# Cross-attention: the sums of exponentials over two key chunks are added on GpSimd and VectorE before the product with ones

**Profile.** How to read it: one execution, slowest core, us unless ns; L and a number is a source line. 1 busy time by engine, 2 the same in 40 slices (tenths; PEclk the granted TensorE clock), 3 DMA queues, 4 the chain that set the end, 5 groups by cost and what they waited for, 6 DMA issues and landing times. The chain is left out here.

```text
span 1967.6 us, 39960 instructions
## 1 busy us (share of the span) xinstructions
PE 1763.2 (90%) x13928; PEld 1455.0 (74%) x13928; DVE 1118.2 (57%) x2281; ACT 666.0 (34%) x1417; POOL 400.1 (20%) x618
## 2 busy tenths in 40 slices
PE   2798888898888899589999999999959999999998
PEld 2587677777776777567777777777648889898896
DVE  4565566666666654447777777777643333323333
ACT  4343344343344442234354354354332111111111
POOL 1222233333233331212122122122100000000000
PEclk7798999999999998789999999999879999999999
DMA  4001111111111110453454454454251101101010
GB/s 148 8 18 39 39 38 38 47 53 47 40 38 38 38 28 27 134 137 101 117 149 103 119 143 107 123 135 112 62 172 66 43 21 43 42 22 43 21 43 22
DMA packets 164434, 135.96 MB, mean 69 GB/s; under 512 B 64576, under 2 KB 134400, under 8 KB 164352
## 3 DMA queue, kind: packets, MB, share of 16 engines
q1 hardware_dynamic: 164352, 135.02, 25.0%
HBM read 56.78 MB, written 27.33 MB: 43 GB/s over the span
## 5 line engine op out<-in xcount | busy, mean ns | idle before, releaser
L92 PE MATMUL f_bank<-f_xt_hi,f_w 128*128 128x256 f32 x1024 | 292.3, 285 | 1.8 <-DVE f_xt_lo L1980 1.8
L94 PE MATMUL f_bank<-f_xt_hi,f_w 128*128 128x256 f32 x1024 | 290.3, 284 | 0.0
L93 PE MATMUL f_bank<-f_xt_lo,f_w 128*128 128x256 f32 x1024 | 288.6, 282 | 0.0
L1990 DVE TENSOR_SCALAR f_hq<-f_bank,f_b 128x256 fp8e4<-128x256 f32 x128 | 61.8, 483 | 253.0 <-ACT f_hq L1946 252.0
L92 PEld LDWEIGHTS f_bank<-f_xt_hi,f_w 128*128 128x128 f32 x1024 | 193.9, 189 | 3.9 <-issue 2.1
L1946 ACT ACTIVATE f_hq<-f_bank,f_b 128x256 fp8e4<-128x256 f32 x128 | 60.5, 473 | 402.7 <-PE f_bank L94 402.7
L93 PEld LDWEIGHTS f_bank<-f_xt_lo,f_w 128*128 128x128 f32 x1024 | 194.6, 190 | 0.4
L94 PEld LDWEIGHTS f_bank<-f_xt_hi,f_w 128*128 128x128 f32 x1024 | 192.6, 188 | 0.0
L1622 DVE TENSOR_REDUCE c_mx<-c_bank 128x2 f32<-128x512 f32 x256 | 165.2, 686 | 35.9 <-PE c_bank L1372 35.9
L1537 ACT ACTIVATE c_pt<-c_bank 128x512 f32<-128x512 f32 x256 | 132.2, 614 | 90.3 <-PE c_bank L1389 90.3
L1637 DVE RECIPROCAL c_rec<-c_bank 128x256 f32<-128x256 f32 x64 | 112.5, 1758 | 54.1 <-PE c_bank L1405 52.5
(11 more groups left out here) (222 smaller groups left out, 4292.1 us busy)
## 6 DMA issues: line engine op xcount, KB each, us to landing
c_kst<-c_k_hi SPq DMA_DIRECT2D x128, 128.0 KB, 2.4
c_qst<-c_q_hi SPq DMA_DIRECT2D x128, 128.0 KB, 3.4
d_xt<-in_xt SPq DMA_DIRECT2D x16, 518.0 KB, 4.6
d_xn<-in_x SPq DMA_DIRECT2D x16, 512.0 KB, 3.4
x_scratch<-d_x SPq DMA_DIRECT2D x16, 512.0 KB, 3.2
c_xr<-x_scratch SPq DMA_DIRECT2D x16, 512.0 KB, 5.4
c_kst<-c_k_lo SPq DMA_DIRECT2D x64, 128.0 KB, 2.4
c_qst<-c_q_lo SPq DMA_DIRECT2D x64, 128.0 KB, 3.3
```

Of the source, the lines that this page charges most:

```text
L92: pe.matmul(out, lhi, rhi, start=first, stop=False)
L93: pe.matmul(out, lhi, rlo, start=False, stop=False)
L94: return pe.matmul(out, llo, rhi, start=False, stop=last)
L1990: dve.tensor_scalar(hq[:, par, m, :], bank[j % 4][:, L:2 * L], b1[:, m:m + 1], 0.0, ALU.add, ALU.max, saturate=False)\
```

**Timings so far.**

| | before |
|---|---|
| median of 3 runs | 1973.94 us (1966.79 to 1975.92) |
| the profiled execution's own time | 1970.26 us |
| its span | 1967.6 us |
| TensorE busy, 900 to 1300 us of the span | 97.4, 97.0, 97.0 and 97.7 us of each 100 |
| VectorE busy there | 74.2, 74.4, 77.0 and 75.7 us |
| ScalarE busy there | 45.0, 41.3, 42.8 and 46.0 us |
| GpSimd busy there | 21.7, 21.5, 23.4 and 24.9 us |
| granted TensorE clock there | 1.00 |

**Reference program.**

```python
scores = jnp.einsum('bhqd,bhkd->bhqk', qh, kh) * scale
attn = jax.nn.softmax(scores, axis=-1)
out = jnp.einsum('bhqk,bhkd->bhqd', attn, vh)
concat = out.transpose(0, 2, 1, 3).reshape(B, LQ, D_MODEL)
return concat @ Wo + bo
```

**Patch.** For each head the two key chunks of the exponentials are added into one of five slots of `key_sum`: heads 0, 1 and 2 of each group of four on GpSimd, ahead of the rest of its work for the batch, and head 3 on VectorE, ahead of the normalization of the group before. A slot is written again once the product that read it is done. The product with ones takes the sum in one matmul per head where it took two; it waits for the sums. `bv_rows`, used once at the start, shares its memory with `key_sum`.

```diff
--- before.py
+++ after.py
@@ -1114,6 +1114,7 @@
     STACK, FULL = 3 * DH, 3 * DH + 2
     SCALE = float(DH) ** -0.5
     SLOTS = 2 * GH
+    SUMS = GH + 1
     ctx = ExitStack()
     with ctx:
         def sb(name, shape, dt=F32):
@@ -1136,7 +1137,6 @@
         bq = sb("bq", [P, GROUPS])
         bk = sb("bk", [P, GROUPS])
         bv = sb("bv", [P, KT])
-        bv_rows = sb("bv_rows", [P, KT, P])
         bo = sb("bo", [P, D])
         xr = [sb(f"xr{i}", [P, NC, D]) for i in range(2)]
         cx = [sb(f"cx{i}", [P, CT, L]) for i in range(2)]
@@ -1158,6 +1158,8 @@
         m_lo = sb("m_lo", [H2, L], F32R)
         pt = sb("pt", [P, SLOTS, NC * L])
         rec = sb("rec", [P, L])
+        key_sum = sb("key_sum", [P, SUMS, L])
+        bv_rows = key_sum[:, 0:KT * P // L, :].rearrange("p s (k n) -> p (s k) n", n=P)
         o = sb("o", [P, GROUPS, L])
         o_hi = sb("o_hi", [P, KT, L], F32R)
         o_lo = sb("o_lo", [P, KT, L], F32R)
@@ -1192,12 +1194,14 @@
         maxes = sig("maxes", H2)
         m_los = sig("m_los", 1)
         recs = sig("recs", GROUPS)
+        sums_v = sig("sums_v", GROUPS)
         outs = sig("outs", GROUPS)
         y_s = sig("y", 3 * NC)
         x2_s = sig("x2", NC)
         cx_los = sig("cx_los", 1)
         o_los = sig("o_los", GROUPS)
         x_bo = sig("x_bo", NC)
+        sums_p = sig("sums_p", (GH - 1) * GROUPS)
         rss = sig("rss", 2 * NC)
 
         xr_in = [sem(f"xr_in{i}") for i in range(2)]
@@ -1231,6 +1235,15 @@
 
             eng.sem_inc(carried, 1)
 
+
+        def sum_keys(eng, b, h, done):
+
+            if h < SUMS:
+                after(eng, pv_mm, b, back=1)
+            else:
+                after(eng, pv_mm, b, (h - SUMS) // GH + 1)
+            after(eng, exps, b, h + 1)
+            eng.tensor_tensor(key_sum[:, h % SUMS, :], pt[:, h % SLOTS, 0:L], pt[:, h % SLOTS, L:2 * L], ALU.add).then_inc(done.sem, 1)
 
         block = ctx.enter_context(nc.Block())
 
@@ -1398,13 +1411,16 @@
                     after(pe, outs, b, g - 1)
                 else:
                     after(pe, y_s, b, 4, 1)
-                for left, lhs in ((0, v[par]), (L, None)):
-                    for c in range(NC):
-                        for j in range(GH):
-                            h = GH * g + j
-                            last = pe.matmul(bank[4 + g % 2][j * DH:(j + 1) * DH, left:left + L],
-                                             ones[:, :] if lhs is None else lhs[:, c, h * DH:(h + 1) * DH],
-                                             pt[:, h % SLOTS, c * L:(c + 1) * L], start=c == 0, stop=c == NC - 1)
+                for c in range(NC):
+                    for j in range(GH):
+                        h = GH * g + j
+                        pe.matmul(bank[4 + g % 2][j * DH:(j + 1) * DH, 0:L], v[par][:, c, h * DH:(h + 1) * DH],
+                                  pt[:, h % SLOTS, c * L:(c + 1) * L], start=c == 0, stop=c == NC - 1)
+                after(pe, sums_p, b, (GH - 1) * (g + 1))
+                after(pe, sums_v, b, g + 1)
+                for j in range(GH):
+                    last = pe.matmul(bank[4 + g % 2][j * DH:(j + 1) * DH, L:2 * L], ones[:, :], key_sum[:, (GH * g + j) % SUMS, :],
+                                     start=True, stop=True)
                 last.then_inc(pv_mm.sem, 1)
 
             def transpose_max(b, newest):
@@ -1593,7 +1609,7 @@
 
         @block.vector
         def _(dve):
-            for x in (xt_los, k_los, q_los, maxes, m_los, recs, outs, y_s, x2_s):
+            for x in (xt_los, k_los, q_los, maxes, m_los, recs, sums_v, outs, y_s, x2_s):
                 x.open(dve)
 
             def x_low(b):
@@ -1683,7 +1699,10 @@
             def step(b, par, ahead):
                 nb, np_, mb_ = plus(b, 1), 1 - par, plus(b, 2)
                 for g in range(GROUPS):
-                    normalize(b, g)
+                    sum_keys(dve, b, GH * (g + 1) - 1, sums_v)
+                    if g:
+                        normalize(b, g - 1)
+                normalize(b, GROUPS - 1)
 
                 def some(hs):
                     if ahead:
@@ -1712,7 +1731,7 @@
 
         @block.gpsimd
         def _(pool):
-            for x in (cx_los, o_los, x_bo, rss):
+            for x in (cx_los, o_los, x_bo, sums_p, rss):
                 x.open(pool)
 
             def context_low(b, par):
@@ -1755,6 +1774,9 @@
             add_bias((0, 0), 0)
 
             def step(b, par, ahead):
+                for h in range(H2):
+                    if h % GH < GH - 1:
+                        sum_keys(pool, b, h, sums_p)
                 if ahead > 1:
                     context_low(plus(b, 2), par)
                 for g in range(GROUPS):
```

**Estimate beforehand.** TensorE, about 97% busy, looked like the bound, but the first group's wait for GpSimd's sums, then VectorE's pace, were to outweigh its saving: about 1 us a batch, 16 us in all, giving 1989 us (8 in 10: 1972 to 2004).

**Effect.** The edit cost 1.6% of the run time.

The changed kernel took 2003.05 us (2000.45 to 2003.76, 4 runs) where the kernel before took 1970.37 us (1966.15 to 1975.92, 4 runs): a ratio of 1.0162, 95% interval 1.0129 to 1.0194. It is slower, by about 33 us.

The account below looks back on a forecast made before the run.

Parts of the forecast that it names:

- The saving on TensorE: Second layer, product with ones: half of 16 matmul records a group go, 0.48 us a group, 31 us over 64 groups.
- The first wait: First group of each batch: GpSimd's three sums end near 1025.95, TensorE needs them at 1024.47; stall about 1.5 us.
- VectorE's slack: Behind each batch's first group: about 1.35 us, used up by three additions (1.3 us); last normalization 1 to 1.2 us later.
- each batch grows by about 1 us, 16 us in all: Second layer: the late last normalization delays the values' projection, for which TensorE already waited; about 1 us a batch, 16 in all.
- The range: Whole kernel: 1989 us, 8 times in 10 between 1972 and 2004; slower by over 0.5% with chance 0.65.
- The five slots, a rival cause: Rival from the follow-up runs, no chance given: five slots tie each group's sums to the product of the group before.

**Why the prediction held its direction and missed in size.**

The main cause: in each batch TensorE waits 1.62 us for the sums of the first of the four groups of heads, which GpSimd can't begin before it has done the layer norm's row scales of the batch before. With the product of that group alone put back to two matmuls and no sums, the kernel took 1976.84 us instead of 2003.05, level with the kernel before (ratio 1.0026, 0.9999 to 1.0053), and the second layer gave back 31.3 of the 36.5 us that it had grown. That run takes away the group's additions with the wait. With all additions kept, on a constant tile, and TensorE waiting for none (the second key chunk left out of the sums), the kernel took 1976.98 us, and the second layer gave back 26.4 us.

- **The saving on TensorE.** It was put at 0.48 us for each of 64 groups, 31 us if nothing waited. With no additions at all and one matmul for two, the second layer fell by 17.6 us only (642.4 to 624.8), as TensorE's weight loads then waited for VectorE's normalizations, 0.9 us in each batch.
- **The first wait.** Forecast from GpSimd's 0.736 us for an addition and the end of its row scales: 1.5 us of stall, and the group 1.2 us late. Measured: 1.62 us of idle TensorE, and the next scores 1.42 us late. This step held.
- **VectorE's slack.** It was said that three more additions of 0.43 us use up the 1.35 us that VectorE had to spare in a batch behind the first group, and that the last normalization ends 1 to 1.2 us late. The direction held: in one batch read in the trace, 0.15 us of wait is left behind the first group, where 0.61 and 0.70 us had stood. The size missed: the last reciprocal began 1.72 us late, 1.42 us of it from the first group. The other 0.3 us is what the additions took beyond the slack: of the three behind that group's product two ran at 0.43 us, and the last, begun while GpSimd was at a sum of its own, at 0.88. The batch's first addition took 0.94 us in the same way, but VectorE waited behind it in any case. The Trainium skill says on the page "SBUF — State Buffer", in the section "Who interferes with whom", that a VectorE instruction with two SBUF inputs contends with a GpSimd instruction that reads SBUF; the trace agrees, with VectorE's addition at about twice its time where GpSimd had begun first. Where VectorE began 0.04 us ahead, it kept its 0.43 us, and GpSimd's addition took 0.98 us instead of 0.73. In the mean GpSimd's additions took 810 ns for 736.
- **The step that failed: each batch grows by about 1 us, 16 us in all.** At full clock a batch grew by 1.74 us (38.48 against 36.74), and 16 times that is 28 us. What was left out altogether is the clock: after the 1.6 us wait the granted clock fell to 0.50 in six of thirteen batches; one of them took 39.75 us, about 1.5 us more than a batch at full clock (38.19). With TensorE kept at work through the wait by repeats of a product, the clock stayed at 1.00, batches took 38.2 to 38.5 us, and the second layer 8.3 us less. The Trainium skill, "TensorE: Matmul & The Clock Gate", section "What's actually happening", says that the gate is set by how busy TensorE has been; the trace agrees, as filling the wait alone kept the clock.
- **The range.** 1972 to 2004 us held the 2003.05 us, at its edge; the centre of 1989 was 14 us low, for the two terms above. That the range held the time although the clock had no place in it is in part luck.

In sums of the second layer, from profiled executions: the halved product gives 17.6 us; the additions alone, computed and not awaited, cost 27.7 (likely somewhat high, as VectorE's met GpSimd's more than in the change, 857 ns each for 660); the rest, 26.4, is put down to the wait for them, about 8 of it to the half clock. 27.7 + 26.4 - 17.6 = 36.5. The five slots, a rival cause, were not it: with thirteen, and the wait filled so that the clock stayed up, a batch took 38.2 us against 38.5 with five.

Open: why, with the same wait of 1.6 us, the clock fell in six of thirteen batches with five slots and in eleven of thirteen with thirteen.

**What to carry to other kernels.**

Before work is moved from TensorE to other engines, look at where the first consumer stands in those engines' queues: a sum that GpSimd can start only behind the last batch's tail stalls TensorE, however idle GpSimd is on average (busy 21 to 25 us of 100 before the change). A busy share of 97% on TensorE does not make its work the only bound: VectorE was 1.35 us a batch away from it, and an addition that takes 0.43 us took up to 0.94 when GpSimd was already at one of its own. Count a stall of TensorE together with the clock that follows it.

**What the runs showed of the hardware.**

A wait of TensorE of 1.6 to 1.7 us was followed by a granted clock of 0.50 for about 3 us (0.79, 0.50 and 0.86 in three neighbouring windows of 2 us), in six of thirteen batches with five slots, at about 1.5 us a time in five of the six. With thirteen the fall came within the wait and lasted longer (0.89, 0.50, 0.50, 0.50 and 0.91 in five windows of one batch), and batches at 0.92 took 40.83 to 41.08 us instead of 38.02 to 38.19. More work on TensorE, done inside the wait, made the second layer faster: 695.6 to 667.6 us with thirteen slots.

Additions of 128 x 256 fp32 from SBUF on VectorE and on GpSimd lengthen each other, and in the batches read it depended on which began first. VectorE's took 0.43 us where it began 0.04 us ahead of GpSimd's, which then took 0.98 us instead of 0.73; begun while GpSimd was at work, VectorE's took 0.77 to 0.94 us. The layer norm's last scaling on VectorE, which lies beside GpSimd's first sums, went from 0.55 to 0.95 us.
